# Four cross-attention layers on 8 cores: other order in the entries of L2 and L3, and splits spread over the units of the MLPs

## The chip, the cores and the metric

One Trainium2 chip, 8 cores, one batch element on each; all cores run the same program and exchange nothing. The time is in device microseconds of the slowest core, launch included; a profiled execution also gives a span, from the first to the last instruction of a core. TensorE is the engine for matrix products, VectorE and ScalarE work on what it leaves in its 8 banks, POOL is GpSimd, SP issues the weight DMAs.

## The reference

Four layers in a row on x (112 x 512 per core) with the same context ctx (375 x 512): L0 and L3 are latent attentions (keys and values from the context and from x), L1 has two cross-attentions (L1a, L1b), L2 one.

```python
# L0, L3
h = jnp.concatenate([x, latents], axis=1)                 # 375 + 112 rows
q, (kmat, v) = latents @ q_w + q_b, split(h @ kv_w + kv_b)  # 16 heads of 32
out = rmsnorm(softmax(masked(q @ kmat.T / 32)) @ v @ out_w + out_b + latents)
return gelu(out @ mlp_w1 + mlp_b1) @ mlp_w2 + mlp_b2 + latents
# L1: two cross-attentions of 16 heads of 128, with one bias key and value, then an MLP
x = x + attend(ln(x), ctx); x = x + attend2(ln(x), ctx); x = x + mlp(ln(x))
# L2: one cross-attention of 16 heads of 32, then an MLP
x = x + attend(ln(x), ctx); x = x + mlp(ln(x))
```

Every MLP goes from 512 to 2048 and back.

## The kernel before

**Units.** Weights come in units of 128 x 2048 fp32 (1 MB): a unit ("k", g), ("v", g), ("q", g), ("o", g) holds 512 columns of a projection; g = 0 is L0, 1 to 4 L1a, 5 to 8 L1b, 9 L2, 10 L3; ("w1", m, u) and ("w2", m, u), u = 0 to 3, belong to the MLP of layer m. A unit is loaded by two DMAs of 512 KB. Most products are made exact by three fp32r products (`mm3`, lines 540 to 542: high x high, high x low, low x high); for these a unit is *split*: ScalarE copies each half of it to a second slot as its high part (line 728), VectorE writes the low part over the raw one (line 869). A split unit so holds two slots, home and high. Queries, fc1 and the turned rows are plain fp32 products.

**The plan.** `make_plan` (line 86) writes out one list of items, and every engine goes through that list in its order and does its share of each item; engines meet at semaphores. So an item's place sets its place on TensorE, ScalarE, VectorE and POOL at once. The items: ("keys", g, c) and ("values", g, t) are 12 products each into one of two banks, then an eviction (ScalarE for V; ScalarE and VectorE for K); "query" is 16 plain products, ScalarE's bias, and VectorE's high and low parts (chunk 0 in the item, chunks 1 to 3 in "other queries"). "scores" (line 603) fills a bank for each of two heads, and each bank must first be emptied by VectorE's mask and minimum ("low", line 938) of the pair before; "exps" is ScalarE (line 787); "norm" VectorE (lines 946, 950); "turn" transposes on TensorE (line 615) and ScalarE evicts; "pv" (line 636), "attended" (ScalarE and VectorE), "out". In L2 and L3, (c, p) is chunk c of four heads and its pair p of heads. `enter_wide` puts the first three scores, `wide_attention` the eight steps after.

**Boundaries.** `boundary(i, between, behind)`: VectorE adds (line 973), takes the statistics, POOL raises to a power, VectorE scales; then TensorE turns the rows (line 657) between "warm" products of the identity (line 547; four at norms 0 to 4, none at 5 and 6, and three at every "h"), and ScalarE (after loading a table, line 724) and VectorE write hT, which the next query or fc1 reads. Items in `between` stand ahead of the turn, those in `behind` after it. DVE line 967 is the next residual sum.

**MLPs.** `mlp`: fc1 u (line 669), ScalarE's gelu (line 831), VectorE's high and low parts (lines 1022, 869), and fc2 u - 1; the split of w2 u stands ahead of fc1 u (for u > 0) on ScalarE, so gelu u stands behind it.

**SP and the slots.** `UNITS` (line 246) is the order in which units are first named by a split, load or reading item of the plan. SP (line 478) issues the DMAs in that order; for each it waits until the unit that last held the slot has been read for the last time. `place_units` (line 267) goes through the plan with 12 slots (`SLOTS`), a list `idle` of the free ones in the order in which they came free, and at each item hands the first idle one to the next unit in `UNITS`, if that unit's first item is there or if `enough` holds. Then a first half of a split takes the first idle one as its high part. `enough` runs ahead 81 items and takes a unit's slots back only when its last read lies over 6 items behind:

```python
            for u in [u for u in soon if DONE[u] < q - AHEAD]:
                spare += len(soon.pop(u))
            if following < len(UNITS) and FIRST[UNITS[following]] <= q:
                spare -= 1
...
            if q in splits and q > at:
                spare -= 1
...
            if spare < 0:
                return False
```

A high part whose slot was another's waits on ScalarE for that one's last read.

Of the kernel before, what the change touches and what calls it, by code (L numbers as in the profile page):

```python
# [85 lines left out]
def make_plan():  # L86
# [13 lines left out]
    def put(*items):  # L100
        plan.extend(items)

    def both(unit):
        return [("split", unit, piece) for piece in (0, 1)]

    def split(unit, pieces=(0, 1)):
        put(*[("split", unit, i) for i in pieces])

    def pair(kind, g, n):
        return [(kind, g, n // 2, n % 2)] if 0 <= n < 2 * GC else []  # L110

    def enter_wide(g, *fillers):

        put(*pair("scores", g, 0), *pair("exps", g, 0), *fillers[0])
        put(*pair("scores", g, 1), *pair("exps", g, 1), *fillers[1])
        put(("other queries", g), *pair("norm", g, 0), *fillers[2])
        put(*pair("scores", g, 2), *fillers[3])

    def wide_attention(g, fillers, between=()):

        for n in range(2 * GC):
            c = n // 2
            put(*pair("turn", g, n), *pair("norm", g, n + 1), *pair("scores", g, n + 3), *pair("exps", g, n + 2), *fillers[n])
            if n % 2 == 1:
                if c > 0:
                    put(("out", g, c - 1))
                put(("pv", g, c), ("attended", g, c))
        put(*between, ("out", g, GC - 1))
# [32 lines left out]
                split(("v", g + 2))  # L161
        put(*between, ("out", g, GC - 1))

    def mlp(m, behind):

        for u in range(MU):
            put(("load", ("w1", m, u)))
            if u > 0:
                split(("w2", m, u))
            put(("fc1", m, u))  # L170
            if u == 0:
                split(("w2", m, u))
            if u > 0:
                put(("fc2", m, u - 1))
        for u in behind:
            split(u)
        put(("fc2", m, MU - 1))

    def boundary(i, between=(), behind=()):

        put(("add", i), ("layernorm", i), *between, ("warm", "norm", i), ("turn_h", i), ("warm", "h", i), *behind, ("resid", i + 1))

    def first_scores(g):

        return [("scores", g, 0), ("other queries", g), ("exps", g, 0), ("norm", g, 0)]
# [10 lines left out]
    wide_attention(0, [[("values", 0, 2), k_1[0]], [k_1[1], ("values", 0, 3)], [o_0[0], ("keys", 0, 3)], [o_0[1], ("keys", 1, 0)],  # L196
                       [v_1[0], ("keys", 1, 1)], [v_1[1], ("keys", 1, 2)], [("keys", 1, 3)], [("values", 1, 0)]], [("values", 1, 1)])
    boundary(0, [("values", 1, 2)])
    mlp(0, [("k", 2)])
    boundary(1, [("keys", 2, 0)], [*both(("v", 2)), ("query", 1), *first_scores(1), ("values", 2, 0)])  # L200

    head_attention(1, ("k", 3), (), 1, 1)
# [5 lines left out]
        head_attention(g, ("k", g + 2))  # L208
    head_attention(8, None, [("keys", 9, 3)])
    boundary(3, [("values", 9, 0)])  # L210
    mlp(1, [("o", 9)])
    boundary(4, [("values", 9, 1)], [("query", 9)])
    v_10, o_10 = both(("v", 10)), both(("o", 10))
    enter_wide(9, [], [], [("values", 9, 2)], [])
    wide_attention(9, [[], [], [v_10[0]], [], [v_10[1]], [], [], []], [("values", 10, 0)])
    boundary(5, [("values", 10, 1)], [("values", 10, 2)])
    mlp(2, [("k", 10)])

    boundary(6, [], [("x_split", 1), ("query", 10), ("keys", 10, 0)])
    enter_wide(10, [("keys", 10, 1)], [], [("keys", 10, 2)], [])  # L220
    wide_attention(10, [[("values", 10, 3)], [o_10[0], ("keys", 10, 3)], [], [o_10[1]], [], [], [], []])
    boundary(7)
    mlp(3, [])
    put(("add", 8))
    return plan


PLAN = make_plan()

NTH, _seen = {}, {}  # L230
# [909 lines left out]
```

How the kernel before makes its waits and increments, by code:

```python
        @block.sync  # L478
        def _(sp):
            for unit in UNITS:
                slot, old = HOME[unit]
                if old is not None:
                    sp.wait_ge(*slot_free(old))
                for piece, arrived in enumerate(raw_in[slot]):
                    if unit[0] == "ctx":
                        ks = slice(2 * piece, 2 * piece + 2)
# [2 lines left out]
                        continue  # L489
                    half = slice(piece * WT // 2, (piece + 1) * WT // 2)
                    sp.dma_start(raw_of(unit)[:, half], w_d[WEIGHTS.index(unit)][:, half]).then_inc(arrived, 16)
                if unit == ("k", 0):
                    sp.dma_start(mask_i[0:LQ, 0:LC].bitcast(I32), mask_int_d.broadcast_to([LQ, LC])).then_inc(mask_i_in, 16)
                    sp.dma_start(x[0:LQ, :], x_d).then_inc(x_in, 16)
                    sp.dma_start(prob[0:LQ, 7, :].bitcast(U8)[:, 0:LC], mask_bool_d.broadcast_to([LQ, LC])).then_inc(mask_b_in, 16)
                    sp.dma_start(value_rows[0:8, 0, :], value_rows_d[0]).then_inc(rows_in, 16)
                    sp.dma_start(value_rows[0:8, 1, :], value_rows_d[1]).then_inc(rows_in, 16)
            sp.wait_ge(added, len(ADDS))
            sp.dma_start(out_d, x[0:LQ, :]).then_inc(out_done, 16)
            sp.wait_ge(out_done, 16)
# [2 lines left out]
        @block.gpsimd  # L504
# [23 lines left out]
                    g = item[1]
                    pool.wait_ge(prepared, 2)
                    if g >= 2 and OF[g - 2].kind == "bias":
```

## Time and profile before

| | us |
|---|---|
| median of 3 runs (538.09 to 554.03) | 540.15 |
| the profiled execution | 539.09 |
| its span, slowest core (core 3) | 537.3 |
| spans of the 8 cores | 530.2 to 537.3 |
| TensorE, VectorE, ScalarE busy | 505.7, 309.8, 293.3 |

All rows below are of core 3, in microseconds from the start of its span. L0 runs from 0 to 122, with its MLP from 93; L1a to 239, L1b to 353, L1's MLP from 357 to 382, L2's attention to 421, its MLP from 429 to 454, L3's attention to 503, its MLP to the end. A row of the timeline gives start, duration, engine, line, operation, what it writes from what, shape, count, and in brackets the idle time of its engine just ahead with what ended it. A granted clock of 1.00 is 2.4 GHz, 0.50 is 1.2 GHz.

### The profile page before, as it was taken

The numbers are of one execution on the slowest core, as the hardware profiler recorded it, in microseconds if no ns is written. First come the engines' busy times: TensorE is split into PE (matmuls) and PEld (weight loads), VectorE is DVE, ScalarE is ACT, GpSimd is POOL, SyncE is SP. The second block draws the span as 40 slices with busy tenths as digits, with TensorE's granted clock in tenths as the row PEclk, the third lists the DMA queues.
The fourth block names the chain that finished last, engine by engine and source line by source line (L and its number), as shares of the span: only waits on it lengthen the run. The fifth ranks groups of instructions, "written<-read, shape, count | busy, mean of one in ns | idle before, by whom it ended". The sixth has DMA issues, their size and how long they took to land.

```text
span 537.3 us, 9073 instructions; the slowest of 8 cores (530.2 to 537.3 us)
## 1 busy us (share of the span) xinstructions
PE 505.7 (94%) x3358; PEld 434.3 (81%) x3358; DVE 309.8 (58%) x682; ACT 293.3 (55%) x638; POOL 14.5 (3%) x33
## 2 busy tenths in 40 slices
PE   6879999999989999999999999999998998899897
PEld 5647787988878999989989989888766797766795
DVE  1563862656465655765574656637568265378373
ACT  2344783646565565655465656646459365358471
POOL 0000000001000000010000000000000100000000
PEclk8877999999999999999999999999989999899999
DMA  8994407793060543554091726669970169701000
GB/s 195 291 286 165 157 7 277 228 318 146 16 222 0 158 157 117 197 184 150 0 271 44 229 85 181 212 195 263 356 232 9 34 211 300 275 29 51 2 1 18
DMA packets 24282, 84.21 MB, mean 157 GB/s; under 512 B 3088, under 2 KB 3968, under 8 KB 24240
## 3 DMA queue, kind: packets, MB, share of 16 engines
q1 hardware_dynamic: 22976, 81.17, 47.7%
q0 software_dynamic: 976, 2.08, 1.4%
q8 instruction: 29, 0.48, 0.4%
q10 hardware_dynamic: 288, 0.37, 0.2%
q14 instruction: 13, 0.11, 0.1%
HBM read 83.37 MB, written 0.23 MB: 156 GB/s over the span
## 4 chain that ended last, share of the span: by engine, by line
PE 68%; issue 16%; ACT 7%; DVE 6%; DMA 2%; SPq 0%; POOL 0%; POOLq 0%; DVEq 0%
PE bank L540 15%; PE bank L542 14%; PE bank L541 14%; PE bank L669 8%; PE bank L587 5%; PE bank L603 5%; PE bank L615 3%; PE bank L628 3%; DVE wsp L869 3%; DMA raw<-weights 2%; ACT wsp L728 2%; ACT prob L787 2%; PE bank L636 1%; ACT L724 1%; DVE K L870 0%
## 5 line engine op out<-in xcount | busy, mean ns | idle before, releaser
L869 DVE TENSOR_TENSOR wsp<-raw,wsp 128x1024 fp32r<-128x1024 f32 x98 | 117.8, 1224 | 45.4 <-ACT wsp L728 45.2
L728 ACT ACTIVATE wsp<-raw 128x1024 fp32r<-128x1024 f32 x98 | 100.8, 1057 | 16.0 <-PE bank L542 12.7
L540 PE MATMUL bank<-ctx,wsp 128*128 128x376 f32 (+1 forms) x176 | 65.5, 372 | 2.5 <-DVE wsp L869 2.5
L540 PE MATMUL bank<-wsp,ctx 128*128 128x512 f32 (+3 forms) x140 | 60.0, 428 | 4.1 <-DVE wsp L869 4.1
L541 PE MATMUL bank<-ctx,wsp 128*128 128x376 f32 (+1 forms) x176 | 61.6, 350 | 0.0
L542 PE MATMUL bank<-ctx,wsp 128*128 128x376 f32 (+1 forms) x176 | 61.1, 347 | 0.0
L669 PEld LDWEIGHTS bank<-hT,raw 128*128 128x128 f32 x512 | 58.8, 192 | 2.5 <-issue 1.6
L669 PE MATMUL bank<-hT,raw 128*128 128x112 f32 x512 | 59.1, 275 | 1.2 <-ACT hT L729 1.2
L542 PE MATMUL bank<-wsp,ctx 128*128 128x512 f32 (+3 forms) x140 | 57.4, 410 | 0.0
L541 PE MATMUL bank<-wsp,ctx 128*128 128x512 f32 (+3 forms) x140 | 57.3, 409 | 0.0
L728 ACT ACTIVATE V<-bank 128x512 f32<-128x512 f32 (+3 forms) x35 | 20.9, 598 | 65.8 <-PE bank L542 65.8
L603 PE MATMUL bank<-K,Q 32*112 32x488 f32 (+2 forms) x240 | 46.7, 381 | 4.0 <-issue 2.4
L587 PE MATMUL bank<-hT,raw 128*128 128x112 f32 x352 | 44.2, 286 | 3.6 <-DMA hT<-x_t 2.5
L587 PEld LDWEIGHTS bank<-hT,raw 128*128 128x128 f32 x352 | 42.9, 202 | 4.2 <-DMA hT<-x_t 2.7
L615 PE MATMUL bank<-ident,prob 112*128 112x112 f32 (+3 forms) x272 | 36.4, 263 | 3.8 <-DVE prob L950 2.8
L603 PEld LDWEIGHTS bank<-K,Q 32*112 32x112 f32 (+1 forms) x240 | 27.9, 174 | 14.2 <-issue 6.9
L540 PEld LDWEIGHTS bank<-ctx,wsp 128*128 128x128 f32 x176 | 33.9, 193 | 6.5 <-issue 5.3
L540 PEld LDWEIGHTS bank<-wsp,ctx 128*128 128x128 f32 (+3 forms) x140 | 27.2, 194 | 13.4 <-issue 4.1
L615 PEld LDWEIGHTS bank<-ident,prob 112*128 112x128 f32 (+3 forms) x272 | 29.5, 142 | 10.1 <-issue 5.4
L787 ACT ACTIVATE prob<-prob,low 112x488 f32<-112x488 f32 (+1 forms) x48 | 31.8, 670 | 8.4 <-DVE low L938 8.4
L870 DVE SCALAR_TENSOR_TENSOR K<-bank,vec,K 128x375 fp32r<-128x375 f32 (+2 forms) x44 | 27.5, 624 | 13.3 <-ACT K L729 13.3
L542 PEld LDWEIGHTS bank<-ctx,wsp 128*128 128x128 f32 x176 | 34.0, 193 | 1.3
(91 smaller groups left out, 759.5 us busy)
## 6 DMA issues: line engine op xcount, KB each, us to landing
raw<-weights SPq DMA_DIRECT2D x152, 512.0 KB, 6.7
brow<-bias_rows POOLq DMA_DIRECT2D x9, 224.0 KB, 6.8
raw<-ctx_t SPq DMA_DIRECT2D x2, 375.0 KB, 10.1
hT<-x_t ACTq DMA_DIRECT2D x1, 224.0 KB, 8.0
x<-x_rows SPq DMA_DIRECT2D x1, 224.0 KB, 14.3
out<-x SPq DMA_DIRECT2D x1, 224.0 KB, 2.4
mask_i<-mask_int SPq DMA_DIRECT2D x1, 164.1 KB, 14.3
vec<-vectors ACTq DMA_DIRECT2D x1, 138.0 KB, 9.2
```

The source lines that it names most:

```text
L540: pe.matmul(out, lhs(HI), rhs(HI), start=start, stop=False)
L541: pe.matmul(out, lhs(HI), rhs(LO), start=False, stop=False)
L542: return pe.matmul(out, lhs(LO), rhs(HI), start=False, stop=stop)
L587: last = pe.matmul(half_bank((T_B, Q_B), c), w[:, k, c * P:(c + 1) * P], hT[:, k, :], start=k == H_ORDER[0], stop=k == H_ORDER[-1])
L603: last = pe.matmul(S_B[S_USERS.index(user) % 2][0:LQ, 0:L.cols], Q[r, a, c * LQ:(c + 1) * LQ], K[r, slot, b, 0:L.cols], start=(a, b) == (H ...
L615: last = pe.transpose((T_B, Q_B)[n][0:m, t * LQ:(t + 1) * LQ], prob[0:LQ, score_row(g, SCORE[g, c] + j), t0:t0 + m], ident[0:LQ, 0:LQ])
L628: last = pe.matmul(PV_B[:, 0:LQ], V[0:m, g % 2, t, c * P:(c + 1) * P], PT[0:m, CHUNK[g, c] % 2, t * LQ:(t + 1) * LQ], start=t == 0, stop=t ...
L669: last = pe.matmul(b[:, c * LQ:(c + 1) * LQ], w[:, k, c * P:(c + 1) * P], hT[:, k, :], start=k == H_ORDER[0], stop=k == H_ORDER[-1])
L728: return act.activation(dst, src, ACT.Copy, scale=scale)
L787: act.activation(row, src, ACT.Exp, bias=low[0:LQ, n % 8:n % 8 + 1], scale=-1.0, accum_out=den[0:LQ, n % 8:n % 8 + 1]).then_inc(s_exp, 1)
L869: return dve.tensor_tensor(dst, src, hi.bitcast(F32), ALU.subtract)
L870: return dve.scalar_tensor_tensor(dst, src, bias, hi.bitcast(F32), ALU.add, ALU.subtract)
```

## The change

`mlp` takes a list `beside` of items for each fc2 but the last instead of units that are split ahead of the last fc2. With it the halves of k2 (L1a) stand behind fc2 1 and fc2 2 of L0's MLP, those of o9 and v10 behind fc2 0, 1 and 2 of L1's MLP (v10, L3's value weights, was split in L2's attention), and those of k10 behind fc2 1 and 2 of L2's MLP. L2's entry is written out: values 2 of L2 right behind the first scores, L3's values 0 behind the second, values 1 and 2 of L3 each one place earlier than before. L3's entry: key chunk 1 ahead of the first scores, chunk 2 and values 3 behind the first and second; o10's first half one step earlier. No product, eviction or DMA is added or taken out.

```diff
@@ -161,7 +161,7 @@
                 split(("v", g + 2))
         put(*between, ("out", g, GC - 1))
 
-    def mlp(m, behind):
+    def mlp(m, beside):
 
         for u in range(MU):
             put(("load", ("w1", m, u)))
@@ -171,9 +171,7 @@
             if u == 0:
                 split(("w2", m, u))
             if u > 0:
-                put(("fc2", m, u - 1))
-        for u in behind:
-            split(u)
+                put(("fc2", m, u - 1), *beside[u - 1])
         put(("fc2", m, MU - 1))
 
     def boundary(i, between=(), behind=()):
@@ -196,7 +194,8 @@
     wide_attention(0, [[("values", 0, 2), k_1[0]], [k_1[1], ("values", 0, 3)], [o_0[0], ("keys", 0, 3)], [o_0[1], ("keys", 1, 0)],
                        [v_1[0], ("keys", 1, 1)], [v_1[1], ("keys", 1, 2)], [("keys", 1, 3)], [("values", 1, 0)]], [("values", 1, 1)])
     boundary(0, [("values", 1, 2)])
-    mlp(0, [("k", 2)])
+    k_2 = both(("k", 2))
+    mlp(0, [[], [k_2[0]], [k_2[1]]])
     boundary(1, [("keys", 2, 0)], [*both(("v", 2)), ("query", 1), *first_scores(1), ("values", 2, 0)])
 
     head_attention(1, ("k", 3), (), 1, 1)
@@ -208,19 +207,21 @@
         head_attention(g, ("k", g + 2))
     head_attention(8, None, [("keys", 9, 3)])
     boundary(3, [("values", 9, 0)])
-    mlp(1, [("o", 9)])
+    o_9, v_10, k_10, o_10 = both(("o", 9)), both(("v", 10)), both(("k", 10)), both(("o", 10))
+    mlp(1, [[o_9[0]], [o_9[1], v_10[0]], [v_10[1]]])
     boundary(4, [("values", 9, 1)], [("query", 9)])
-    v_10, o_10 = both(("v", 10)), both(("o", 10))
-    enter_wide(9, [], [], [("values", 9, 2)], [])
-    wide_attention(9, [[], [], [v_10[0]], [], [v_10[1]], [], [], []], [("values", 10, 0)])
-    boundary(5, [("values", 10, 1)], [("values", 10, 2)])
-    mlp(2, [("k", 10)])
-
-    boundary(6, [], [("x_split", 1), ("query", 10), ("keys", 10, 0)])
-    enter_wide(10, [("keys", 10, 1)], [], [("keys", 10, 2)], [])
-    wide_attention(10, [[("values", 10, 3)], [o_10[0], ("keys", 10, 3)], [], [o_10[1]], [], [], [], []])
+    put(*pair("scores", 9, 0), *pair("exps", 9, 0), ("other queries", 9), ("values", 9, 2), *pair("norm", 9, 0))
+    put(*pair("scores", 9, 1), *pair("exps", 9, 1), ("values", 10, 0), *pair("scores", 9, 2))
+    wide_attention(9, [[]] * 8, [("values", 10, 1)])
+    boundary(5, [("values", 10, 2)])
+    mlp(2, [[], [k_10[0]], [k_10[1]]])
+
+    boundary(6, [], [("x_split", 1), ("query", 10), ("keys", 10, 0), ("keys", 10, 1)])
+    put(*pair("scores", 10, 0), *pair("exps", 10, 0), ("other queries", 10), ("keys", 10, 2), *pair("norm", 10, 0))
+    put(*pair("scores", 10, 1), *pair("exps", 10, 1), ("values", 10, 3), *pair("scores", 10, 2))
+    wide_attention(10, [[o_10[0]], [("keys", 10, 3)], [o_10[1]], [], [], [], [], []])
     boundary(7)
-    mlp(3, [])
+    mlp(3, [[], [], []])
     put(("add", 8))
     return plan
```

## Rows read from the trace of the kernel before

**Rows 1.** The page, busy time of TensorE: busy us (share of the span), instructions.

```profile
PE 505.7 (94%) x3358; PEld 434.3 (81%) x3358; DVE 309.8 (58%) x682; ACT 293.3 (55%) x638; POOL 14.5 (3%) x33
```

**Rows 2.** Windows, core 3: TensorE, its weight loads, VectorE, ScalarE, POOL, granted clock, DMA.

```profile
391.00:398.74 7.74, 7.00 (x31) 4.77 (x29) 4.54 (x18) 3.18 (x10) 0.00 (x0) 0.78 0.70 252
398.74:421.70 22.96, 21.08 (x206) 14.98 (x206) 15.08 (x51) 17.34 (x48) 0.00 (x0) 1.00 0.14 48
...
465.00:476.00 11.00, 10.81 (x50) 7.74 (x50) 6.55 (x21) 4.64 (x11) 0.00 (x0) 0.84 0.20 79
476.00:502.00 26.00, 23.51 (x248) 16.47 (x247) 17.65 (x51) 19.67 (x48) 0.00 (x0) 1.00 0.12 42
```

**Rows 3.** Timeline of TensorE at L2's entry: start us, us, engine, line, operation.

```profile
393.13 1.14 PE L603 MATMUL bank<-K,Q 32*112 32x376 f32 x6 [0.74 <-DVE low L938]
...
395.19 0.63 PE L542 MATMUL bank<-wsp,ctx 128*119 128x512 f32 x1
395.62 0.63 PE L540 MATMUL bank<-wsp,ctx 128*119 128x512 f32 x1
...
397.95 0.40 PE L540 MATMUL bank<-wsp,ctx 128*119 128x512 f32 x1
398.18 0.40 PE L541 MATMUL bank<-wsp,ctx 128*119 128x512 f32 x1
```

**Rows 4.** Timeline of ScalarE, VectorE and TensorE at the second half of v10's split.

```profile
411.59 1.05 ACT L728 ACTIVATE wsp<-raw 128x1024 fp32r<-128x1024 f32 x1
...
412.67 1.23 DVE L869 TENSOR_TENSOR wsp<-raw,wsp 128x1024 fp32r<-128x1024 f32 x1 [0.33 <-ACT wsp L728]
...
413.42 0.79 PE L636 MATMUL bank<-turned,V 128*32 128x112 f32 x24 [0.67 <-issue]
```

**Rows 5.** Timeline of TensorE ahead of L1's MLP, then ahead of L2's MLP.

```profile
353.68 0.40 PE L542 MATMUL bank<-wsp,ctx 128*128 128x512 f32 x1
...
356.70 0.56 PE L669 MATMUL bank<-hT,raw 128*128 128x112 f32 x3 [0.57 <-ACT hT L729]
...
424.07 0.39 PE L542 MATMUL bank<-wsp,ctx 128*128 128x512 f32 x1
...
428.79 0.48 PE L669 MATMUL bank<-hT,raw 128*128 128x112 f32 x3
```

**Rows 6.** Timeline of VectorE and TensorE at the end of L2's MLP.

```profile
452.89 2.36 DVE L869 TENSOR_TENSOR wsp<-raw,wsp 128x1024 fp32r<-128x1024 f32 x2 [1.76 <-ACT wsp L728]
...
454.10 0.40 PE L542 MATMUL bank<-wsp,hidden 128*112 128x512 f32 x1
...
455.17 0.68 DVE L973 TENSOR_TENSOR x<-bank,xb 112x512 f32<-112x512 f32 x1
```

**Rows 7.** Timeline of VectorE at the end of L0's MLP.

```profile
119.80 0.68 DVE L973 TENSOR_TENSOR x<-bank,xb 112x512 f32<-112x512 f32 x1
```

**Rows 8.** Timeline of TensorE at L3's entry, then turn (2,0) of its attention.

```profile
465.04 0.92 PE L603 MATMUL bank<-K,Q 32*112 32x488 f32 x6 [1.57 <-issue]
...
467.28 0.61 PE L540 MATMUL bank<-ctx,wsp 128*128 128x488 f32 x1
467.69 0.61 PE L541 MATMUL bank<-ctx,wsp 128*128 128x488 f32 x1
...
492.20 0.99 PE L615 MATMUL bank<-ident,prob 112*128 112x112 f32 x8
```

**Rows 9.** Weight DMAs issued at 364.1 and 364.5, then those at 367.0 and 367.4.

```profile
DMA to landing us min/median/max: 3.7/4.9/6.0
...
DMA to landing us min/median/max: 6.4/6.9/7.3
```

**Rows 10.** Timeline of TensorE (fc1 2, fc1 3) and ScalarE (gelu 3) in L1's MLP.

```profile
366.84 3.72 PE L669 MATMUL bank<-hT,raw 128*128 128x112 f32 x32
...
373.18 3.72 PE L669 MATMUL bank<-hT,raw 128*128 128x112 f32 x32
...
376.94 1.09 ACT L831 ACTIVATE prob<-bank,vec 128x112 f32<-128x112 f32 x4 [1.49 <-PE bank L669]
```

## The prediction

> **What bounds the kernel now.** I read the page first: TensorE is busy 94% of the span [rows 1], so a reordering that adds and removes no product can win only TensorE's idle time, the time its products run at the lower clock, and waits inside a pair of score products. Next I read the windows by stage [rows 2]. In the stretch from L2's query to its second chunk of scores (391.00 to 398.74) the granted clock is 0.78. In L2's attention (398.74 to 421.70) TensorE is busy 21.08 of 22.96 us. L3's entry (465 to 476) has 0.84, and L3's attention (476 to 502) 2.49 us idle. Last I read the timeline around these places, engine by engine.
>
> **L2's entry.** Before, TensorE does scores (0,0), scores (0,1), values 2 of L2, scores (1,0). Scores (0,1) wait 0.74 us for VectorE to empty the banks of (0,0) [rows 3]. Then the granted clock falls from 2.4 to 1.2 GHz: the products of the value step start 0.43 us apart (395.19, 395.62) and, once the clock is back, 0.23 us apart (397.95, 398.18) [rows 3]. 391.62 to 398.74 is 7.1 us. After the change values 2 stands right behind scores (0,0), so VectorE empties the banks under it, and L3's values 0 stands behind scores (0,1). At the full clock that is two score steps of 0.77 and two value steps of 12 x 0.232 = 2.8: 7.1 us again. So one value step of 2.8 us is done in the same time: **-2.8**. Bounds: 0 (VectorE, now with three query chunks ahead of norm and scores (0,1), holds the next step up as long as the gap did) to -3.0. If the wait goes but the clock still falls, it is -1.4 (seven products by 0.2 later). I take -2.8 because VectorE has two covers of 2.8 us for some 3.5 us of work.
>
> **The splits of L3's value weights (v10).** Two halves leave L2's attention. Each is 1.05 us on ScalarE and 1.23 on VectorE, and each stands in the softmax chain: after the second, VectorE's norm comes 1.23 later, ScalarE's eviction of the turned probabilities comes 1.05 later, and TensorE idles 0.67 ahead of pv (413.42) [rows 4]. Going through the three engines' rows without them, each step behind what it waits for: turn (2,0) comes at 408.65 instead of 409.20, pv 2 at 412.0 instead of 413.42 (now behind two exps on ScalarE), turn (3,1) at 414.1 instead of 415.8: **-1.7**. Bounds: 0 (the chain of low, exp, norm, turn is late anyway) to -2.9 (all 1.88 us idle and the 1.05 of one split).
>
> **L2's end.** Values 1 takes the place of values 0 ahead of the last out, values 2 stands ahead of the turn, and nothing is left between the warm products and the first fc1 of L2's MLP. Before, values 2 stood there (424.47 to 428.79 with the value step of 2.8 in it: 1.5 us of bare time) [rows 5]. The same sequence without a filler is seen at the start of L1's MLP: the value step ends at 354.08, ScalarE evicts it, loads the gelu table and writes hT, and fc1 starts at 356.70: 2.6 us [rows 5]. **+1.1**; bounds 0.7 to 1.6.
>
> **MLP ends.** At L2's MLP end both halves of k10 waited for fc2 2 to free a slot; VectorE ends them at 455.2, and its add starts at 455.17 though fc2's last product ended at 454.5 [rows 6]. With one half behind fc2 1 the add starts at 454.6 and the turn with it: **-0.6** (0.4 to 0.7). At L0's MLP end the add, at 119.80, stands behind a split too [rows 7] and could start 0.8 earlier, but there a key eviction and the table load on ScalarE set hT: **-0.2** (0 to 0.8). At L1's MLP end values 1 of L2 and its eviction cover it: 0.
>
> **L3's entry.** Before, scores (0,0) wait 1.57 us for the first key chunk to leave its bank, and the key products that follow run 0.41 us apart instead of 0.22, eight of them: 1.57 + 8 x 0.19 = 3.1 [rows 8]. After the change key chunk 1 stands in that gap, chunk 2 and values 3 behind the two scores. From there I again follow the engines, the query starting 0.6 earlier at 456.5: key chunk 0 ends at 462.7, chunk 1 at 465.4, scores (0,0) at 466.3, chunk 2 at 468.9, scores (0,1) at 469.8, values 3 at 472.6; scores (1,0) end at 473.9 (0.4 of wait for VectorE), turn (0,0) 474.8, scores (1,1) 475.9, turn (0,1) 476.8, scores (2,0) 477.7, key chunk 3 480.4, pv 0 481.3. o10's first half, one step earlier, holds norm (1,0) until then, which key chunk 3 covers. Two steps on, turn (2,0) starts at 487.5 instead of 492.2 [rows 8]: 4.7, less the 0.6 above some 4: **-4.0**. Bounds: -2.3 (the 0.8 comes back as waits, values 3 no longer covers turn (0,1)) to -5.0 (half of the 2.49 idle in L3's attention goes too [rows 2]).
>
> **What the change adds: L1's MLP.** Both halves of v10's split are new here, and o9's stand earlier. ScalarE and VectorE have room: from fc1 to fc1 TensorE takes 6.3 us (366.84 to 373.18), ScalarE at most a gelu and four halves, 1.1 + 4 x 1.05 = 5.3, VectorE 1.0 + 4 x 1.23 = 5.9 [rows 4, 10]. The load order is the trouble. A unit's place follows its first mention in the plan, so SP now loads o9 ahead of w1 2, and v10 ahead of w1 3. And the planner looks ahead: at the split of w2 3 it counts, with six entries of grace, two slots each for v9, o9, v10 and units 1, 2 and 3 of w2, and one each for units 2 and 3 of w1: 14, over its 12. From 81 entries ahead of that point it therefore hands out a slot only when the unit's first use comes. Followed: k9's slots go to o9, o8's to w1 2 and w2 2, w1 1's to v10, w2 0's to w1 3, w1 2's to w2 3. So w1 3 is issued when fc2 0 is done, at 367.03 (before, v10 was issued there), not at 350.6 as before, and w2 3 at 370.6. A unit issued at 367.03 landed 6.4 (first half) and 7.3 (second) us after its issues: 373.4 and 374.7 [rows 9]. fc1 3 wants both halves at 373.2 [rows 10]: 0 to 1.5 us of wait. w2 3 at 370.6 lands at 376 to 378; its splits on ScalarE stand ahead of gelu 3, which starts at 378.5 instead of 376.94, VectorE's hidden 3 ends at 381, and the last fc2 starts at 381 instead of 379.5. In all **+1.5**; bounds 0 and 9.4 (below).
>
> A rule beside that: the Trainium skill, "DMA: Bandwidth & Descriptors", section "Anatomy of one DMA — SWDGE (gpsimd) path", puts a transfer at 2.0 us plus its bytes by 436 GB/s, for the POOL path. As an estimate that is 3.2 us for such a half, both landed by 371, and the +1.5 would be 0. The rows, with 3.7 to 7.3 us from issue to landing when the queue is full [rows 9], don't agree; the result it gives is the first rival.
>
> **Sum.** -2.8 - 1.7 + 1.1 - 0.6 - 0.2 - 4.0 + 1.5 = -6.7. The profiled execution took 539.09 (span 537.3), near the median of 540.15. 539.1 - 6.7 = **532.4**. 2% of 540.15 is 10.8 us, about what a measurement of this kernel can tell from no change.
>
> **Rivals.**
> 1. The weights land in time in L1's MLP: 3.7 to 6.0 is what an uncrowded unit took [rows 9]. Term 0, time 530.9. Against it: v10 is issued 2.9 us ahead on the same queue.
> 2. The clock falls elsewhere: L2's end now has some 1.1 us idle ahead of fc1, and a fall costs about 1.5 as it did in either entry [rows 3, 8]. 533.9, or 535.4 if L2's own fall stays too. Against it: L1's MLP starts at full clock after a like sequence, though with four warm products more.
> 3. The softmax chain on VectorE and ScalarE is the bound, and fillers taken from the attentions are missed there: L2's entry -1.4, v10 0, L3 -2.3: 539.1 - 1.4 + 1.1 - 0.6 - 0.2 - 2.3 + 1.5 = 537.2. For it: the idle 2.49 in L3's attention with fillers in place.
> 4. Slower: w1 3's slot is not w2 0's but w2 1's, and is free only after fc2 1. The load is issued at 373.4, lands at 379.8 to 380.7; fc1 3 waits 7.5 to 7.9 and starts at the lower clock, 1.5 more: term +9.4, 540.3. It decides once the landing passes about 380; one entry of error in my following of the slots does that.
>
> **Numbers.** Forecast 0.48, rivals 1 to 4: 0.17, 0.18, 0.12, 0.05. The forecast's own range is 530.5 to 534.5 (L3's entry and the splits half way to their bounds, L1's MLP between 0.5 and 2.5). For 8 in 10 I go from 528.5 (rival 1 with L3's and v10's better ends) to 537.8 (rival 3 with half a microsecond for the runs' spread). Faster by over 2% means under 529.3: 0.08, all bounds good at once. Slower by over 2% (551) needs two of rival 4: 0.02.
>
> **What would show it.** Right: no granted clock under 1.00 in either entry; L2's score pair followed at once by a value product; the add of L2's MLP end within 0.1 us of fc2; a wait for a weight DMA or a late gelu 3 in L1's MLP; 2.6 us from L2's last value step to fc1. Wrong: the first fc1 of L2's MLP at 1.2 GHz; turn products of L3 waiting for VectorE by more than 1 us each; fc1 3 of L1's MLP waiting over 5 us.

## The result, and the profile after

The changed kernel takes 541.62 us (median), the kernel before 539.19 beside it; the ratio is 1.0055, 95% interval 1.0039 to 1.0071. It is slower by half a per cent, where 532.4 was forecast. In the profiles of e5 and e6 below some cores ran at a granted clock of 0.81 for 159 us of L0 and L1 (65.7 to 224.5 on core 0 of e5); their stages are left out there, and ratios are of executions at the higher clock.

The profiled execution took 540.76. Three of its spans (before, the eight lay between 530.2 and 537.3):

```profile
core 0: 539.0 us, clock 0.981
core 1: 529.4 us, clock 0.989
core 2: 537.7 us, clock 0.990
```

To see where, I cut each core's time at the starts of the first fc1 of every MLP and of every layer's first query (both stand in TensorE's timeline; on core 0 L2's MLP starts at 433.20 and L3's query at 462.76, which is 29.6), in us:

| stage | before | after | predicted change |
|---|---|---|---|
| L0's MLP to L1's query | 30.7 | 32.3 | -0.2 |
| L1's MLP to L2's query | 31.2 | 33.5 to 39.0 by core | +1.5 |
| L2's query to its MLP | 40.9 (39.4 on cores 0, 1) | 38.1 | -2.8 - 1.7 + 1.1 |
| L2's MLP to L3's query | 28.3 | 29.6 | -0.6 |
| L3's query to its MLP | 50.9 | 47.1 | -4.0 |

L1 (232.7, 232.8) and L3's MLP are unchanged. Core 0 adds up to 1.6 + 0.1 + 7.8 - 2.8 + 1.3 - 3.8 = +4.2 against core 3 of before. It reached the first fc1 2.4 us earlier (that part takes 86.5 to 93.4 in before, by core), which leaves +1.8; the spans differ by 1.7. So both attentions gained nearly what they should (2.8 of 3.4 and 3.8 of 4.0), and three of the four MLPs gave it back.

**The entries.** Windows of core 0 (TensorE, its loads, VectorE, ScalarE, POOL, clock, DMA): L2's entry, its attention, L3's entry, to be held against [rows 2], where the clock was 0.78 and 0.84.

```profile
398.10:406.15 8.05, 8.05 (x43) 5.74 (x42) 4.61 (x18) 3.79 (x11) 0.00 (x0) 1.00 0.94 295
406.15:427.80 21.65, 20.51 (x206) 14.74 (x206) 12.72 (x49) 15.50 (x46) 0.00 (x0) 1.00 0.19 76
466.50:480.30 13.80, 13.80 (x66) 9.86 (x65) 7.35 (x22) 5.40 (x14) 0.00 (x0) 1.00 0.55 222
```

TensorE is busy for the whole of both entries, at 2.4 GHz. Its timeline there, and at L3's turn (2,0) (494.18):

```profile
398.79 0.77 PE L604 MATMUL bank<-K,Q 32*112 32x376 f32 x6
399.50 0.50 PE L541 MATMUL bank<-wsp,ctx 128*119 128x512 f32 x1
...
402.49 0.77 PE L604 MATMUL bank<-K,Q 32*112 32x376 f32 x6
...
406.15 0.78 PE L604 MATMUL bank<-K,Q 32*112 32x376 f32 x6
...
433.20 0.56 PE L670 MATMUL bank<-hT,raw 128*128 128x112 f32 x3 [0.92 <-ACT hT L730]
...
462.76 3.72 PE L588 MATMUL bank<-hT,raw 128*128 128x112 f32 x32
471.74 0.93 PE L604 MATMUL bank<-K,Q 32*112 32x488 f32 x6
475.46 0.92 PE L604 MATMUL bank<-K,Q 32*112 32x488 f32 x6
...
494.18 0.96 PE L616 MATMUL bank<-ident,prob 112*128 112x112 f32 x8
```

No score step of the entries has idle time ahead of it any more (0.74 in [rows 3], 1.57 in [rows 8]). From the first scores to scores (1,0) it is 406.15 - 398.79 = 7.36 us with two value steps in it.

**The MLP ends.** TensorE's waits on core 0 by line (total, times, longest) have one row that before hasn't:

```profile
PE bank L541 <- DVE hidden L870: 4.7, 3, 1.6
```

Three waits of 1.56 for a low part of `hidden`: one at the last fc2 of L0's, L1's and L2's MLP. What VectorE did ahead of the first and last of them, with ScalarE and TensorE:

```profile
107.69 2.95 ACT L729 ACTIVATE wsp<-raw 128x1024 fp32r<-128x1024 f32 x3 [1.76 <-PE bank L543]
108.77 1.23 DVE L870 TENSOR_TENSOR wsp<-raw,wsp 128x1024 fp32r<-128x1024 f32 x1 [1.76 <-ACT wsp L729]
110.67 1.23 DVE L870 TENSOR_TENSOR wsp<-raw,wsp 128x1024 fp32r<-128x1024 f32 x1 [0.67 <-ACT wsp L729]
111.18 1.09 ACT L832 ACTIVATE prob<-bank,vec 128x112 f32<-128x112 f32 x4 [0.55 <-PE bank L670]
112.15 1.07 ACT L729 ACTIVATE wsp<-raw 128x1024 fp32r<-128x1024 f32 x1
113.25 1.23 DVE L870 TENSOR_TENSOR wsp<-raw,wsp 128x1024 fp32r<-128x1024 f32 x1 [1.36 <-ACT wsp L729]
114.39 0.39 DVE L1023 CAST hidden<-prob 128x448 fp32r<-128x448 f32 x1
115.50 0.49 PE L541 MATMUL bank<-wsp,hidden 128*112 128x512 f32 x1 [1.56 <-DVE hidden L870]
...
455.50 1.23 DVE L870 TENSOR_TENSOR wsp<-raw,wsp 128x1024 fp32r<-128x1024 f32 x1 [1.36 <-ACT wsp L729]
...
457.74 0.48 PE L541 MATMUL bank<-wsp,hidden 128*112 128x512 f32 x1 [1.56 <-DVE hidden L870]
```

In the plan's order ScalarE writes three high parts in a row: k2's first half, then both halves of w2 3. The first 0.95 us of `x3` end at 108.64 and VectorE starts. Its next low part should follow at once at 110.0, since the second high part is there by about 109.7 and the third by 110.64; instead each starts one ScalarE half late (0.67 of idle), and the last only when ScalarE's *fourth* half (k2's second, behind gelu 3, 112.15 to 113.2) is written. The low part of hidden 3, and with it the last fc2, stands behind that.

**L1's MLP.** The chain of waits of core 0 in this stretch:

```profile
366.37 0.33 SPq L492
...
366.74 9.10 DMA raw<-weights
...
375.88 6.40 PE bank L670 x30
...
382.30 1.09 ACT prob L832 x4
383.39 0.96 ACT wsp L729
...
384.38 1.23 DVE wsp L870
...
385.94 0.64 DVE hidden L870
...
386.62 0.49 PE bank L541
```

w1 3 is issued as fc2 0 ends, its second half lands 9.10 us later (before, [rows 9]: 6.4 to 7.3 for the unit in that place), and fc1 3 runs at half the clock; then follows the same late half on VectorE (384.38). TensorE's timeline on core 0 and the window over fc1 3:

```profile
366.17 3.72 PE L670 MATMUL bank<-hT,raw 128*128 128x112 f32 x32
...
374.64 0.47 PE L670 MATMUL bank<-hT,raw 128*128 128x112 f32 x2 [1.96 <-issue]
375.88 6.39 PE L670 MATMUL bank<-hT,raw 128*128 128x112 f32 x30 [0.77 <-DMA raw<-weights]
```

```profile
374.60:382.00 7.40, 6.59 (x32) 6.42 (x32) 3.08 (x3) 2.11 (x2) 0.00 (x0) 0.54 0.78 249
```

The 30 products take 6.39 us where core 1 has 3.6. On core 1 the same DMA needed 6.35:

```profile
362.53 6.35 DMA raw<-weights
368.92 3.62 PE bank L670 x30
```

The stage is 33.5 there and 39.0 on core 0, and the kernel's time is that of the slowest core.

On cores 2 and 5 (38.4 and 38.8) it is w2 3 that comes late. Its second half lands 11.47 us after its issue on core 2 and 12.01 on core 5; fc1 3 waits only 1.0 and 1.7, but the last fc2 waits 3.92 and 3.75 for a low part of `hidden`, of which 1.56 is the wait of the other MLPs. TensorE on core 2:

```profile
372.20 0.45 PE L670 MATMUL bank<-hT,raw 128*128 128x112 f32 x2 [0.22 <-issue]
373.43 3.60 PE L670 MATMUL bank<-hT,raw 128*128 128x112 f32 x30 [0.78 <-DMA raw<-weights]
...
383.73 0.77 PE L541 MATMUL bank<-wsp,hidden 128*112 128x512 f32 x1 [3.92 <-DVE hidden L870]
```

### The profile page after: what moved, and what is told of

The parts are those of the page before. It is cut to its first block, busy times and chain, and to the rows that moved or that the text cites. A ratio compares the mean times of both kernels' runs of the same rounds, so it can differ in the third digit from the quotient of the medians.

```text
span 539.0 us, 9073 instructions; the slowest of 8 cores (529.4 to 539.0 us)
## 1 busy us (share of the span) xinstructions
PE 504.1 (94%) x3358; PEld 432.9 (80%) x3358; DVE 309.8 (57%) x682; ACT 292.7 (54%) x638; POOL 14.6 (3%) x33
## 4 chain that ended last, share of the span: by engine, by line
PE 67%; issue 15%; ACT 7%; DVE 6%; DMA 4%; SPq 1%; POOL 0%; POOLq 0%; DVEq 0%
PE bank L541 14%; PE bank L543 13%; PE bank L542 13%; PE bank L670 8%; PE bank L588 5%; PE bank L604 5%; DMA raw<-weights 4%; PE bank L616 3%; DVE wsp L870 3%; PE bank L629 3%; ACT wsp L729 2%; ACT prob L788 1%; PE bank L637 1%; ACT L725 1%; DVE K L871 0%
## 5 line engine op out<-in xcount | busy, mean ns | idle before, releaser
L670 PEld LDWEIGHTS bank<-hT,raw 128*128 128x128 f32 x512 | 61.5, 199 | 6.7 <-issue 5.0
L670 PE MATMUL bank<-hT,raw 128*128 128x112 f32 x512 | 62.3, 283 | 4.9 <-ACT hT L730 2.2
L541 PE MATMUL bank<-ctx,wsp 128*128 128x376 f32 (+1 forms) x176 | 64.5, 366 | 1.9 <-DVE wsp L870 1.9
L541 PE MATMUL bank<-wsp,ctx 128*128 128x512 f32 (+3 forms) x140 | 58.0, 415 | 4.9 <-DVE wsp L870 4.9
L542 PE MATMUL bank<-ctx,wsp 128*128 128x376 f32 (+1 forms) x176 | 60.9, 346 | 0.0
L543 PE MATMUL bank<-ctx,wsp 128*128 128x376 f32 (+1 forms) x176 | 60.8, 345 | 0.0
L543 PE MATMUL bank<-wsp,ctx 128*128 128x512 f32 (+3 forms) x140 | 55.7, 398 | 0.0
L542 PE MATMUL bank<-wsp,ctx 128*128 128x512 f32 (+3 forms) x140 | 55.5, 396 | 0.0
L588 PE MATMUL bank<-hT,raw 128*128 128x112 f32 x352 | 44.4, 287 | 4.3 <-DMA hT<-x_t 2.2
L588 PEld LDWEIGHTS bank<-hT,raw 128*128 128x128 f32 x352 | 43.1, 203 | 5.0 <-DMA hT<-x_t 2.4
L541 PEld LDWEIGHTS bank<-ctx,wsp 128*128 128x128 f32 x176 | 33.5, 190 | 5.8 <-issue 4.2
L541 PEld LDWEIGHTS bank<-wsp,ctx 128*128 128x128 f32 (+3 forms) x140 | 26.1, 187 | 13.6 <-DVE wsp L870 4.3
L543 PEld LDWEIGHTS bank<-ctx,wsp 128*128 128x128 f32 x176 | 33.5, 191 | 1.2
```

Source lines behind the costliest of these rows:

```text
L541: pe.matmul(out, lhs(HI), rhs(HI), start=start, stop=False)
L542: pe.matmul(out, lhs(HI), rhs(LO), start=False, stop=False)
L543: return pe.matmul(out, lhs(LO), rhs(HI), start=False, stop=stop)
L588: last = pe.matmul(half_bank((T_B, Q_B), c), w[:, k, c * P:(c + 1) * P], hT[:, k, :], start=k == H_ORDER[0], stop=k == H_ORDER[-1])
L670: last = pe.matmul(b[:, c * LQ:(c + 1) * LQ], w[:, k, c * P:(c + 1) * P], hT[:, k, :], start=k == H_ORDER[0], stop=k == H_ORDER[-1])
```

## The experiments

**The theory.** Two mechanisms. First, the semaphore counts: VectorE's split waits until `w_hi`, the number of high parts that ScalarE has written, reaches a number worked out from the unit's place in the list of splits, which holds only while the two halves of a unit stand side by side in the plan. k2's, k10's and v10's now stand apart, with the split of w2 3 between (and o9's, with that of w2 2). By the formula the second half of w2 3 waits for four high parts from k2's first on, and in the plan's order the fourth is k2's second half. Second, the late slots of w1 3 and w2 3. The rival for both: spread splits are free, and only the load order costs.

**e1: the counts from the halves' own places.** In `split_done` (TensorE's wait, counted the same way; the idle time above ends with `hidden`, so with VectorE) and in VectorE's split:

```diff
-            return w_split, 2 * SPLITS.index(unit) + piece + 1
+            return w_split, NTH["split", unit, piece] + 1
...
-                n = 2 * SPLITS.index(unit) + piece + 1
+                n = NTH[item] + 1
```

> The changed kernel with one thing else: each half of a split is counted at its place in the plan, instead of at its unit's place (twice the unit's number plus the half). Theory 1 (a wait on the wrong half): with the halves of k2, v10 and k10 set apart, VectorE's low part of w2 3's second half waits for a half that stands behind gelu 3, and hidden 3 and the last fc2 with it. Then the 1.56 us idle ahead of the last fc2 goes in L0's and L2's MLP; from fc1 0 to the next query L0's MLP takes 30.6 instead of 32.3 us, L2's 27.9 instead of 29.6, and L1's MLP loses 1 to 1.6 of its excess. Time 541.6 - 4.5 = 537, ratio 0.992 to the changed kernel. Theory 2 (three halves in a row crowd ScalarE and VectorE): the idle time stays, 541.6.

The profiled execution took 535.83; there is no ratio from this run. In its profile L0's MLP is 30.5 and L2's 27.7 on all cores, so +1.6 and +1.3 became -0.2 and -0.6. L1's MLP is still 32.6 to 36.9 by core.

**e2: the slots in time.** `AHEAD` is the grace after which the planner takes a slot back.

```diff
-AHEAD = 6
+AHEAD = 2
```

> The changed kernel with the planner's grace at 2 plan entries instead of 6, so that its look ahead fits into 12 slots at L1's MLP and units get slots before their first use: there v10 follows k9's slot, w1 3 that of w1 0 and w2 3 that of w1 1. Theory 1 (late weights): w1 3 is issued about 6 us earlier and lands before fc1 3; L1's MLP, from fc1 0 to the next query, takes 33 us or less on every core instead of 33.4 to 39.1, the wait for the weight DMA and the fall of the clock there go. Time 541.6 - 4 = 537.5. Theory 2 (the three halves and their counts delay the MLP by themselves): the excess of 2 to 8 us stays, 541.6.

It took 535.75 us, ratio to the kernel before 0.9955 (0.9939 to 0.997); all ratios below are to it too. L1's MLP is 33.0 on all eight cores, none with a wait of fc1 for weights; L0's and L2's keep 32.3 and 29.6. The waits view still shows the three waits for hidden:

```profile
PE bank L541 <- DVE hidden L870: 4.7, 3, 1.6
```

**e3: both edits.**

> Both edits together, halves counted by the plan's order and the grace at 2. If late weights and the wrong half are all that the forecast missed, L1's MLP takes 31.2 us as before the change, L0's 30.6, L2's 27.9, and the entries' gains stay: 539.2 - 2.8 - 0.6 - 4.0 = 531.8, some 1.4% under the kernel before. If something else holds MLP 1 (the queue of weight loads itself, shared by the cores), 533 to 536.

It took 530.12 us, ratio 0.9854 (0.983 to 0.9878): faster than both kernels. All stages agree over the cores: 30.5, 31.2, 38.1, 27.7, 47.1. VectorE's three low parts now follow each other (core 0, L0's MLP), and no product of an fc2 waits for hidden:

```profile
112.06 3.50 DVE L870 TENSOR_TENSOR wsp<-raw,wsp 128x1024 fp32r<-128x1024 f32 x3 [1.76 <-ACT wsp L729]
115.59 0.39 DVE L1023 CAST hidden<-prob 128x448 fp32r<-128x448 f32 x1
```

In L1's MLP 33.0 - 31.2 = 1.8 are the counts' price, and what lies above 33.0 in the changed kernel (0.5 to 6.0) the late weights', if the two add up: in e1, with the counts alone mended, the cores lie 1.4 to 5.7 above 31.2.

**e4: the control.** AHEAD 2 in the kernel before.

> The kernel before with the grace at 2 alone, a control: its loads were there in time, so 539.2, no difference. If the grace by itself gives or costs something, the second run's difference is to be read against this one.

There is no ratio from this run; every stage in its profile is as before (30.7, 31.2, 40.9, 28.3, 50.9). In this kernel, whose loads came in time, the smaller grace changes no stage.

**e5: the spread alone.** The kernel before, with only

```diff
-    mlp(0, [("k", 2)])
+    k_2 = both(("k", 2))
+    mlp(0, [[], [k_2[0]], [k_2[1]]])
...
-    mlp(2, [("k", 10)])
+    k_10 = both(("k", 10))
+    mlp(2, [[], [k_10[0]], [k_10[1]]])
```

with `mlp` taking `beside`, o9's split where it was, and the counts as they were.

> The kernel before with one edit: the two halves of L1's and L3's key splits stand behind fc2 1 and fc2 2 of L0's and L2's MLPs, as in the change; the running counts stay as they were. Theory (the counts hold the last unit's split behind the second key half): from the first fc1 to the next query L0's MLP goes from 30.7 to 32.3 us and L2's from 28.3 to 29.6, everything else as before: 539.1 + 1.6 + 1.3 = 542.0, ratio 1.0055; VectorE's split of unit 3 ends behind ScalarE's second key half, and the last fc2 waits 1.56 for hidden 3. Rival 1 (the prediction's step: spread splits cost nothing and free the add): -0.2 and -0.6, 538.3, ratio 0.9985. Rival 2 (the delay in the changed kernel comes from its other load order): as before, ratio 1.000.

Ratio 0.9996 (0.9974 to 1.0017): by the time alone the theory (1.0055) fell, and either rival (0.9985 and 1.000) would do. The profile says otherwise. L0's MLP is 32.3 and L2's 29.5 on the four cores read (2, 3, 6, 7), as the theory had it, with the same wait behind ScalarE's fourth half; but L2's stage is 39.4 and L3's 49.4 on these, 1.5 less each, though nothing there was edited. The timeline of core 3 (VectorE in L0's MLP, TensorE in L2's entry and in L3's), then a window over L2's entry:

```profile
108.93 1.23 DVE L871 TENSOR_TENSOR wsp<-raw,wsp 128x1024 fp32r<-128x1024 f32 x1 [1.35 <-ACT wsp L730]
...
388.13 1.13 PE L605 MATMUL bank<-K,Q 32*112 32x376 f32 x6 [0.74 <-DVE low L940]
...
459.69 0.92 PE L605 MATMUL bank<-K,Q 32*112 32x488 f32 x6 [1.56 <-issue]
```

```profile
386.60:392.20 5.60, 4.86 (x27) 3.15 (x26) 3.94 (x17) 3.18 (x10) 0.00 (x0) 1.00 0.87 202
```

Both waits are there to the hundredth, and the clock stays at 1.00: 1.6 + 1.2 lost in the MLPs, 2 x 1.5 got back. "Everything else as before" was the wrong part of the expectation. That the edit is what kept the clock up is not shown (last section).

**e6: L3's entry alone**, the change's lines from `boundary(6, ...)` to the `wide_attention` behind it, in the kernel before.

```diff
-    boundary(6, [], [("x_split", 1), ("query", 10), ("keys", 10, 0)])
+    boundary(6, [], [("x_split", 1), ("query", 10), ("keys", 10, 0), ("keys", 10, 1)])
...
```

> The kernel before with L3's entry alone in the new order (key chunk 1 behind chunk 0, chunk 2 and values 3 behind the two first scores, chunk 3 and the output weights' halves later). Theory (each part's gain stands by itself, the entry's is the clock and the waits there): L3 from its query to the next fc1 goes from 50.9 to 47.1 us, no low clock in the entry, the other stages as before: 539.1 - 3.8 = 535.3, ratio 0.993. Rival (the entry gains only because L2's MLP ends otherwise in the changed kernel): L3 at 49.5 or more, ratio 0.997 or more.

Ratio 0.9926 (0.9895 to 0.9958). L3 is 47.1 on every core read; a window over its entry on core 0:

```profile
459.00:472.00 13.00, 13.00 (x72) 8.85 (x70) 9.90 (x31) 6.93 (x18) 0.00 (x0) 1.00 0.56 195
```

The entry's gain stands by itself. With e5's 49.4, the old order at full clock, it splits into 1.5 for the clock and 2.3 for the rest, the 1.56 of wait among it.

**e7: v10's splits alone.** e3 with L2's old order and its value fillers:

```diff
-    put(*pair("scores", 9, 0), *pair("exps", 9, 0), ("other queries", 9), ("values", 9, 2), *pair("norm", 9, 0))
-    put(*pair("scores", 9, 1), *pair("exps", 9, 1), ("values", 10, 0), *pair("scores", 9, 2))
-    wide_attention(9, [[]] * 8, [("values", 10, 1)])
-    boundary(5, [("values", 10, 2)])
+    enter_wide(9, [], [], [("values", 9, 2)], [])
+    wide_attention(9, [[]] * 8, [("values", 10, 0)])
+    boundary(5, [("values", 10, 1)], [("values", 10, 2)])
```

> The changed kernel with the counts mended and AHEAD 2, and L2's entry and its value fillers in the order of before, but v10's splits still in L1's MLP. It prices v10's splits by themselves. By the prediction's term of -1.7 L2's stage (query to the next fc1) is 40.9 - 1.7 = 39.2 us, the time 530.1 + 1.1 = 531.2, and the low clock is still in the entry. Rival 1 (the splits were hidden, the order alone won): 40.9, 532.9. Rival 2 (the splits' term is right in part; 0.6 of the shortfall of the measured -2.8 against the predicted -3.4 sits here): 39.8, 531.8.

There is no ratio from this run (its profiled execution took 533.86). L2 is 39.6 on all cores, all with the low clock in the entry, so the splits' absence is worth 40.9 - 39.6 = 1.3, between the prediction's 1.7 and rival 2's 1.1. The order has the rest, 39.56 - 38.13 = 1.4. The window over the entry on core 3:

```profile
390.00:397.26 7.26, 6.52 (x27) 4.25 (x27) 4.08 (x17) 3.18 (x10) 0.00 (x0) 0.76 0.97 312
```

**e8: the counts once more**, e1's kernel.

> The changed kernel with the counts of the split's halves taken from their place in the plan and nothing else, once more for an interval. Theory (the counts cost 1.8 in L0's MLP, 1.9 in L2's and some 1.7 in L1's): 541.0 - 5.4 = 535.6, ratio to the kernel before 0.993 to 0.995. L1's MLP still 32.6 to 37 us by core, as its weights come late. Rival (the counts matter only where the weights are in time, so L1's MLP hides nothing and the gain is 3.7): 537.3, ratio 0.9965.

Ratio 0.9958 (0.9908 to 1.0007), which holds both expectations and so decides nothing by the time. The profile repeats e1: 30.5, 27.7 and, in L1's MLP, 31.2 to 35.9 by core. On core 2 (31.2) the weights came in time.

## Why the prediction was wrong, point by point

**The step that failed: the splits set apart are free.** The terms of -0.2 and -0.6 (and 0 at L1's MLP end) were priced as if a half's place in the plan were all that VectorE waits for. It also waits for a number, and the number counted halves by unit. The first three MLPs so lost 1.56 us of TensorE each ahead of the last fc2: +1.6, +1.8 and +1.3 in place of -0.2, 0 and -0.6. That is 5.5 us of the miss. e1 and e3 show it by taking it away, e5 by making it alone (in L0's and L2's MLP). With the counts mended the two terms come out at -0.2 and -0.6, as forecast. On core 0 the forecast's -6.7 became +4.2: of the 10.9 between them 5.5 are this step, 4.5 the next term and 0.8 the two attentions.

**The term that was mis-sized: late weights in L1's MLP, +1.5.** The slots went as followed for w1 3: it is issued when fc2 0 is done, and fc1 3 waits for it. w2 3 took w2 0's other slot rather than w1 2's, so its first half was issued 1.1 us behind w1 3's (367.49 and 366.37 on core 0) and not 3.6. That its halves landed at 377.1 and 379.3 there, near the 376 to 378 forecast, is luck: they left some 2.5 us earlier, but took 9.6 and 11.2 us. What was off is the landing. 7.3 us was one core's row in one execution; w1 3's second half took 6.35 (core 1) to 9.10 us (core 0), w2 3's 7.9 (core 1) to 12.0 (core 5). On core 0 fc1 3 waited 1.96 + 0.77 = 2.7 us instead of up to 1.5; on cores 2 and 5 the last fc2 waited longest, for w2 3. On these three the clock fell in that MLP, which the term didn't have at all. Without the counts' 1.8 the term is 0.5 to 6.0 by core, and the slowest of eight cores takes the far end.

The Trainium skill, "DMA: Bandwidth & Descriptors", section "Anatomy of one DMA — SWDGE (gpsimd) path", with its 2.0 us plus bytes by 436 GB/s for the POOL path, gave some 3.2 us as an estimate. The 6.35 to 12.0 us that SP's loads took here don't agree.

**L2: -3.4 forecast, -2.8 measured** (against the 40.9 of most cores). The wait and the low clock are gone, as the prediction said, and the score pair is followed by a value product. The stretch that was to take 7.1 took 7.36. v10's splits gave 1.3 instead of 1.7 (e7); the order with the bare end gave 1.4 instead of 2.8 - 1.1 = 1.7.

**L3: -4.0 forecast, -3.8 measured** (e6 alone the same). Turn (2,0) stands 494.18 - 462.76 = 31.42 us behind the query, 35.1 before.

**The rivals.** Rival 1 (weights in time) happened on no core of the changed kernel's profile: fc1 3 waited for its second half on each, 0.2 to 0.8 us. Rival 2 (the clock falls elsewhere) happened in part, though in L1's MLP and not at L2's end. Rival 3 didn't: TensorE's score steps have no waits in the entries. Rival 4's price (+9.4) was near core 0's +7.8, but not its mechanism: the slot was w2 0's, as the prediction had it.

**The signs.** All that the prediction named for being right came, and none of those for being wrong: the full clock in both entries, a value product behind the score pair, 0.03 us from fc2's end to the add at L2's MLP end, late weights, 2.62 us from L2's last value step to fc1 (430.58 to 433.20). None of them looked ahead of the last fc2, where the failed step shows.

The forecast's sum without the +1.5 is -8.2. e3, in which neither late weights nor counts cost anything, is 1.46% faster than before, 7.9 us (6.6 to 9.2); its stages add up to -7.3. So the other terms were right to within 0.6 us each; the changed kernel paid two prices that an edit of two lines and one constant take away.

## What to carry to other kernels

Before a step of a written-out plan is split or moved, look up how each semaphore's target number is made: a number derived from a unit's rank and not from the step's own place can make an engine wait for work that stands later, and here a gap in the trace was what told of it. Price a late load by the slowest of the cores that load at once, and ask whether the wait is followed by products at the lower clock. A gain that rests on the clock (1.5 us per entry here) can also come or go without any edit of that stage, so take the parts from stages of the trace, not from the total alone.

## What was not expected of the hardware

A wait and the fall of the clock don't always go together. In the kernel before, core 1 has the 0.74 us wait of [rows 3] and keeps the full clock (TensorE's timeline, then a window), as core 0 does:

```profile
389.93 1.15 PE L603 MATMUL bank<-K,Q 32*112 32x376 f32 x6 [0.74 <-DVE low L938]
```

```profile
385.00:396.00 11.00, 10.26 (x71) 7.83 (x71) 6.36 (x26) 5.16 (x16) 0.00 (x0) 1.00 0.89 259
```

and in e1 core 1 lost the clock in L3's attention, where TensorE was busy throughout, also in the 11.00 us ahead (L3 48.6 there, 47.1 elsewhere):

```profile
476.00:484.00 8.00, 8.00 (x66) 6.00 (x64) 5.21 (x15) 5.01 (x12) 0.00 (x0) 0.79 0.16 64
```

Why it fell there and not with the waits of e5 stays open. With e7's order and mended counts it fell in L2's entry on all eight cores, in e4 too, in the kernel before on six, in e6, which edits nothing ahead of it, on five. In e5 it fell there on none of the four cores read and on three of the other four, and in L3's entry, where the kernel before loses it on all eight, on two of these.
